# Attention row sums: TensorE broadcast of the reciprocals, or two DMAs through a row in DRAM

## Chip, cores and metric

One Trainium2 chip, one of its cores. The time is device microseconds of one execution; lower is better. A comparison by several rounds gives an interval. All data are in float32 except a few 0/1 and mask matrices.

## What is computed

Two transformer layers over `x` of shape (2, 1024, 256), batch 2, sequence 1024, width 256. What matters here is the causal attention of each layer:

```
s = einsum(q, k) - 1e30 * (i < j)
p = softmax(s, axis=-1)
o = einsum(p, v)
x = x + gate * (o @ w_o)
```

Layer 0 has 16 heads of width 128 in 4 groups that share keys and values. Layer 1 is a low-rank (latent) attention, 16 heads, whose values are 64 wide in the latent space. Layer norms and a small feed-forward lie between the two; after layer 1 comes a router with 64 experts.

The softmax is not normalised before it is used. The kernel multiplies the exponentials into the values first and scales the product by the reciprocal of the row sum afterwards.

## The kernel before, in words

Both layers run the same loop: 4 groups of 4 heads, for each group 2 batch rows, so 8 passes a layer (`n = g * B + b`). A pass handles 8 query tiles of 128 queries (`TT = 8`). `attention_steps` writes the order of one pass out by hand as a list of steps; TensorE, ScalarE and VectorE each walk it (`ACT_STEPS` and `DVE_STEPS` are the same list with the copies of turned tiles moved ahead). Iteration `i` of the list holds the scores of query tile `i` and, between them, the work on tile `i - 1`:

- **S**: scores of one head into a PSUM buffer `sco` (lines 442 to 452); VectorE takes the negated row maximum (line 917), ScalarE the exponentials into `Pr`, with the row sum in `rsum` (line 724). Two buffers `sco` alternate. **N** is the same for the first tile of the next pass.
- **T**: turns a 128x128 block of the exponentials for all four heads (line 490); even ones are copied to SBUF by ScalarE (742), odd ones by VectorE (938). At the first T of a tile VectorE makes the reciprocals of the four row sums, one `[128, 4]` instruction into `rinv` (line 935).
- **A**: adds values times turned exponentials into `OTp` (lines 501 and 505). Its result is transposed: partitions are value columns, the free axis is (head, query).
- **R**: therefore the reciprocals are wanted along the free axis, the same on every partition. TensorE makes that from `rinv` by products with the identity, into the PSUM bank `mis` (lines 513 and 516; in layer 1 two heads share the free axis, one on partitions 0 to 63 and one on 64 to 127). ScalarE copies it to `Rs` (line 746), and VectorE multiplies `OTp` by `Rs` into `OTs` (line 943).
- **O**: the output projection of the tile (line 525), into the same bank `mis`; VectorE adds it to `X` (line 947). It stands in the next iteration, behind the first S and the T steps that follow it.
- **P**: projections of the next heads (436, 438), also into `mis`; ScalarE copies them (730) and GpSimd applies the rotary embedding (1235 to 1241).

A tile `t` has `t + 1` T steps, as many A steps and one R, in the order T, T, A, T, A, ..., A, R, A. So R is the last step but one of each tile, and its product is needed when the last A is done. Because `mis` serves R, O and P by turns, TensorE waits in front of each for the reader of the one before (lines 461 to 468).

The SyncE queue (SP, lines 290 to 360) issues the loads. During attention it has little to do: the next group's `WQ` (line 316) and `WOr` (318) three times, layer 1's `rope` and `kcs` (321, 322) and the shared weights `sw13` and `sw2` (324, 325).

Of the kernel before, what the change touches and what calls it, by code (L numbers as in the profile page):

```python
# [30 lines left out]
MOD_ROWS = ((0, 2), (0, 5), (1, 2), (1, 5), (1, 3), (1, 4))  # L31

AHEAD = 2
PLACES5 = ((1, 2), (2, 1), (2, 2), (5, 1), (5, 2), (6, 1), (6, 2), (7, 1), (TT, 0), (TT, 1))
PLACES4 = ((1, 2), (2, 1), (5, 1), (5, 2), (6, 1), (6, 2), (TT, 0), (TT, 1))

# [78 lines left out]
def program(nc, a, out):  # L115
    with ExitStack() as ctx:
# [4 lines left out]
            return ctx.enter_context(nc.semaphore(name))  # L121

        hd = nc.dram_tensor("h_rows", (B * T + P, M), F32, kind="Internal").ap()
        accd = [nc.dram_tensor(f"routed_sum_{u}", (B * T + P, M), F32, kind="Internal").ap() for u in range(2)]

        X = sb("X", [P, NT, M])
# [121 lines left out]

        LNS = {}
        for ph in "ABCD":  # L250
            names = ["stats", "var", "std", "ready", "turned", "hT"]
            names += ["xn"]
            names += ["mm", "used"] if ph != "D" else []
            names += ["free"] if ph == "A" else []
            LNS[ph] = {k: sem(f"{k}_{ph}") for k in names}
# [3 lines left out]
        AT = {}  # L259
        for L in (0, 1):  # L260
            names = ["wos", "vs", "proj", "pc", "ropem", "qk", "scores", "nmax", "exp", "turn", "ptA", "ptV", "av", "rinv", "rt",
                     "rs", "ot", "op", "xadd"]
            names += ["wq", "wo"] if L == 0 else ["wqs"]
            AT[L] = {k: sem(f"{k}_L{L}") for k in names}
        s_hrow, s_hp = sem("h_rows_made"), sem("h_row_parts")
# [23 lines left out]
        @block.sync  # L289
        def _(sp):  # L290
            sp.dma_start(cT[:], a["cT"]).then_inc(s_wm, 16)
            sp.dma_start(wmod[:, 0], a["wmod"][:, 0]).then_inc(s_wm, 16)
            sp.dma_start(X[:], xv).then_inc(s_x, 16)
            for t, n in ((ident, "ident"), (identb, "identb"), (maskb, "maskb"), (trib, "trib"), (onesb, "onesb"), (iota, "iota"),
                         (padid, "padid"), (tokid, "tokid"), (rope, "rope0"), (Wv, "wv")):
                sp.dma_start(t[:], a[n]).then_inc(s_c, 16)
            sp.dma_start(wmod[:, 1], a["wmod"][:, 1]).then_inc(s_w1, 16)
            sp.dma_start(wqu, a["wqu"]).then_inc(s_w1, 16)
            sp.dma_start(wku, a["wku"]).then_inc(s_w1, 16)
            sp.dma_start(wvu, a["wvu"]).then_inc(s_w1, 16)  # L300
            sp.dma_start(wo1, a["wo1"]).then_inc(s_w1, 16)
            sp.dma_start(Wq1[:, :, KVR:D], a["wqr"]).then_inc(s_w1, 16)
            for t, n in ((Wff, "wff"), (Wdown, "wdown"), (gateT, "gateT")):
                sp.dma_start(t[:], a[n]).then_inc(s_sw, 16)
            sp.dma_start(sc_bc[:], a["ffs"].to_broadcast([P, M])).then_inc(s_sw, 16)
            sp.dma_start(qw_bc[:], a["qw"].to_broadcast([P, QR])).then_inc(s_sw, 16)
            sp.dma_start(kvw_bc[:], a["kvw"].to_broadcast([P, KVR])).then_inc(s_sw, 16)

            s = AT[0]
            np_ = NPROJ[0]  # L310
            sp.dma_start(WQ, a["wq"][0]).then_inc(s["wq"], 16)
            sp.wait_ge(s_cw, 1)
            sp.dma_start(WOr, a["wo0"][0]).then_inc(s["wo"], 16)
            with sp.Fori(1, G) as g:
                sp.wait_ge(s["proj"], g * (2 * B * np_))
                sp.dma_start(WQ, a["wq"][g]).then_inc(s["wq"], 16)
                sp.wait_ge(s["wos"], g * B)
                sp.dma_start(WOr, a["wo0"][g]).then_inc(s["wo"], 16)

            sp.wait_ge(s["qk"], 2 * np_ * B * G)  # L320
            sp.dma_start(rope, a["rope1"]).then_inc(s_rope1, 16)
            sp.dma_start(kcs, a["kcs"]).then_inc(s_rope1, 16)
            sp.wait_ge(AT[1]["qk"], 2 * NPROJ[1] * B * G)
            sp.dma_start(sw13, a["sw13"]).then_inc(s_sws, 16)
            sp.dma_start(sw2, a["sw2"]).then_inc(s_sws, 16)

            sp.wait_ge(AT[1]["xadd"], B * G * TT + 1)
            for u in range(RING):
                sp.dma_start(ring[:, u, :], a["we"][u]).then_inc(s_ew[u], 16)
                sp.dma_start(ring2[:, u, :], a["we2"][u]).then_inc(s_ew[u], 16)  # L330

            sp.wait_ge(s_zero, 1)
            sp.dma_start(hd[B * T:B * T + P, :], zero).then_inc(s_pad, 16)
            for u in range(2):
                sp.dma_start(accd[u].rearrange("(t p) m -> p t m", p=P), zero.unsqueeze(1).to_broadcast([P, NT + 1, M])).then_inc(s_pad, 16)

            with sp.Fori(0, NT // 2) as it:
                for u in range(2):
                    sp.wait_ge(s_hrow, it * 2 + (u + 3))
                    sp.dma_start(hd[bass.ds((it * 2 + u) * P, P), :], hrow[:, u, :]).then_inc(s_hst[u], 16)  # L340
            with sp.Fori(1, E // RING) as r:
                for u in range(RING):
                    sp.wait_ge(s_y, (r - 1) * RING + (u + 1))
                    sp.dma_start(ring[:, u, :], a["we"][r * RING + u]).then_inc(s_ew[u], 16)
                    sp.dma_start(ring2[:, u, :], a["we2"][r * RING + u]).then_inc(s_ew[u], 16)
            for u in range(2):
                sp.wait_ge(s_add[u], 16 * (E // 2))
            for c in range(OUT_PARTS):
                w = slice(c * OUT_TILES, (c + 1) * OUT_TILES)
                for u, dst in enumerate((accs, zall)):  # L350
                    sp.dma_start(dst[:, w, :], accd[u][w.start * P:w.stop * P, :].rearrange("(t p) m -> p t m", p=P))\
                      .then_inc(s_ew[c], 16)
            for c in range(OUT_PARTS):
                w = slice(c * OUT_TILES, (c + 1) * OUT_TILES)
                sp.wait_ge(s_fin, c + 1)
                sp.dma_start(ov[:, w, :], X[:, w, :]).then_inc(s_out, 16)
            sp.wait_ge(s_out, 16 * OUT_PARTS)
            for u in range(2):
                sp.wait_ge(s_hst[u], 16 * (NT // 2) + 16)
            sp.wait_ge(s_pad, 48)  # L360
# [3 lines left out]
        def _(pe):  # L364
# [61 lines left out]
            def attention(L):  # L426
# [27 lines left out]
                def group(g, b, last):  # L454
# [1 line left out]
                    before = n * (2 * np_) + np_  # L456
                    user = ("O", TT - 1, -1)
                    for kind, i, j, c in STEPS[L]:
                        if kind == "P" and c >= np_ and last:
                            continue  # L460
                        if kind in "ROP":
                            if user[0] == "O":
                                pe.wait_ge(s["xadd"], (n + user[2]) * TT + (user[1] + 2))
                            elif user[0] == "R":
                                pe.wait_ge(s["rs"], n * TT + (user[1] + 1))
                            else:
                                pe.wait_ge(s["pc"], before + (user[1] + 1))
                            user = (kind, c if kind == "P" else i, 0)
# [226 lines left out]
        def _(act):  # L695
# [23 lines left out]
            def attention(L):  # L719
# [12 lines left out]
                def group(g, b, last):  # L732
                    n = g * B + b
                    before = n * (2 * np_) + np_
                    for kind, i, j, c in ACT_STEPS[L]:
                        if kind == "P" and not (c >= np_ and last):
                            projected(b if c < np_ else 1 - b, i, j, before + c)
                        elif kind == "S" or kind == "N" and not last:
                            exponent(n + (kind == "N"), i, j, c)
                        elif kind == "T" and c % 2 == 0:  # L740
                            act.wait_ge(s["turn"], n * TURNS + (c + 1))
                            af(PTs[:, 0, :], ptp[0][:, :], ACT.Copy).then_inc(s["ptA"], 1)  # L742
                        elif kind == "R":
                            act.wait_ge(s["rt"], n * TT + (i + 1))
                            w = HG * P if L == 0 else 2 * P
                            af(Rs[:, 0:w], mis[:, 0:w], ACT.Copy).then_inc(s["rs"], 1)  # L746

# [113 lines left out]
        def _(v):  # L861
# [9 lines left out]
            def statistics(ph, rows_made=False):  # L871
# [11 lines left out]
                ve.tensor_scalar(t16[:, 3, :], t16[:, 2, :], LN_EPS, None, ALU.add).then_inc(s["var"], 1)  # L883
                v.wait_ge(s["std"], 1)
                link(ve.reciprocal(t16[:, 2, :], t16[:, 4, :]))
                ve.scalar_tensor_tensor(t16[:, 1, :], t16[:, 0, :], -0.5, t16[:, 2, :], ALU.mult, ALU.mult).then_inc(s["ready"], 1)
                v.wait_ge(s["ready"], 1)

            def normalise(ph, t, u):
                s = LNS[ph]  # L890
# [21 lines left out]
            def attention(L):  # L912
# [12 lines left out]
                def group(g, b, last=False):  # L925
                    n = g * B + b
                    for kind, i, j, c in DVE_STEPS[L]:
# [10 lines left out]
                                ve.tensor_copy(PTs[:, 1, :], ptp[1][:, :]).then_inc(s["ptV"], 1)  # L938
                        elif kind == "R":
                            v.wait_ge(s["av"], n * TT + (i + 1))  # L940
                            v.wait_ge(s["rs"], n * TT + (i + 1))
                            w = HG * P if L == 0 else 2 * P
                            ve.tensor_tensor(OTs[:, 0:w], OTp[:, 0:w], Rs[:, 0:w], ALU.mult).then_inc(s["ot"], 1)  # L943
                        elif kind == "O":
# [508 lines left out]
```

## Time and profile before

| what | value |
|---|---|
| runs of the kernel before | 2384.51, 2387.02, 2388.81 us |
| median | 2387.02 us |
| span of the profiled execution, first to last instruction | 2383.3 us |
| mean granted TensorE clock | 0.956 |
| TensorE busy | 2135.0 us of the span |
| VectorE, ScalarE, GpSimd busy | 1032.6, 895.9, 1011.2 us |
| attention of layer 0, of layer 1 | about 103 to 1066 us, about 1178 to 1945 us of the span |

Of the profiled execution the span is shown; its own end-to-end time is not listed apart, and the three runs lie 1.2 to 5.5 us above that span. The busy times are averages over stages that have different limits, so the chain of work that ended last says more: it is followed back from the last instruction, at each step to whatever released it. PE is TensorE's product, PEld its weight load, DVE VectorE, ACT ScalarE, POOL GpSimd, SP SyncE; "issue" is time in which an engine waited for nothing that the profile shows. In the trace one R of layer 0 is 4 matmul records and one of layer 1 is 8, and an A is two records in layer 0 and four in layer 1.

### The profile page before, as it was taken

What the parts mean: (1) busy time and instruction counts of PE and PEld (TensorE: products, weight loads), DVE (VectorE), ACT (ScalarE), POOL (GpSimd) and SP (SyncE); (2) the same over time, 40 slices, a digit from 0 to 9 for tenths busy, and PEclk for the clock granted to TensorE, in tenths of its full rate; (3) what the DMA queues carried; (4) which work ended last, traced back from release to release, by engine and by line L of the source; (5) the groups of instructions that cost most, each with busy time, mean ns of one, the idle gap of its engine ahead of it and who ended that gap; (6) DMA issues with size and microseconds to landing.
All of it is one profiled execution on the core that took longest, in us unless ns stands there. A gap on an engine that the chain in (4) does not pass through costs nothing.

```text
span 2383.3 us, 32442 instructions
## 1 busy us (share of the span) xinstructions
PE 2135.0 (90%) x10544; PEld 1327.4 (56%) x10544; DVE 1032.6 (43%) x2066; ACT 895.9 (38%) x2179; POOL 1011.2 (42%) x905
## 2 busy tenths in 40 slices
PE   7799999999999999986699999999999987878884
PEld 4555555555555555554355555555555556756562
DVE  4533333333334343446544344444444457832223
ACT  2143434343333333335444444444444432223321
POOL 1344444444344444302633535335443313366663
PEclk9799999999999999998799999999999998989887
DMA  6000000000000000000000000000000031058786
GB/s 216 9 1 1 21 1 1 1 20 1 1 1 20 1 1 1 27 1 0 1 1 1 1 1 1 1 1 1 1 1 1 21 112 60 16 145 206 200 199 162
DMA packets 47537, 86.69 MB, mean 36 GB/s; under 512 B 7872, under 2 KB 34496, under 8 KB 46784
## 3 DMA queue, kind: packets, MB, share of 16 engines
q1 hardware_dynamic: 35136, 68.30, 8.8%
q0 software_dynamic: 12288, 16.79, 4.0%
q8 instruction: 83, 1.36, 0.2%
q14 instruction: 30, 0.25, 0.0%
HBM read 67.89 MB, written 17.17 MB: 36 GB/s over the span
## 4 chain that ended last, share of the span: by engine, by line
PE 73%; issue 8%; DVE 7%; POOL 6%; DMA 3%; ACT 2%; SPq 1%; DVEq 0%; POOLq 0%; ACTq 0%
PE sco L451 21%; PE ps L490 11%; PE ps L501 10%; PE ps L525 7%; PE ps L505 6%; PE ps L436 6%; POOL routed_sum L1355 3%; PE ps L438 2%; PE ps L412 2%; DMA big<-h_rows,tokc 1%; DVE nmax L917 1%; PE ps L516 1%; PE ps L513 1%; POOL big L1343 1%; PE sco L452 1%
## 5 line engine op out<-in xcount | busy, mean ns | idle before, releaser
L724 ACT ACTIVATE big<-sco,nmax 128x896 f32<-128x896 f32 (+7 forms) x512 | 378.3, 739 | 335.7 <-DVE nmax L917 332.8
L1235 POOL TENSOR_TENSOR rtv<-big,att 128x512 f32<-128x512 f32 (+1 forms) x134 | 170.7, 1274 | 737.1 <-ACT big L730 725.2
L917 DVE TENSOR_REDUCE nmax<-sco 128x1 f32<-128x896 f32 (+7 forms) x512 | 383.3, 751 | 192.2 <-PE sco L452 190.7
L938 DVE COPY PTs<-ps 128x512 f32<-128x512 f32 x288 | 199.2, 692 | 609.5 <-PE ps L490 609.5
L490 PE MATMUL ps<-ident,big 128*128 128x128 f32 x2304 | 344.3, 278 | 27.8 <-ACT big L724 27.8
L490 PEld LDWEIGHTS ps<-ident,big 128*128 128x128 f32 x2304 | 253.9, 141 | 199.4 <-issue 149.5
L742 ACT ACTIVATE PTs<-ps 128x512 f32<-128x512 f32 x288 | 172.1, 597 | 451.0 <-PE ps L490 448.8
L451 PE MATMUL sco<-hT,big 128*128 128x512 f32 (+3 forms) x768 | 305.9, 509 | 18.2 <-issue 16.3
L501 PE MATMUL ps<-PTs,att 128*128 128x512 f32 x576 | 299.3, 601 | 0.0
L451 PEld LDWEIGHTS sco<-hT,big 128*128 128x128 f32 x768 | 134.8, 192 | 158.3 <-issue 144.9
L451 PE MATMUL sco<-big 128*128 128x512 f32 (+3 forms) x512 | 193.5, 482 | 14.9 <-issue 14.1
L525 PE MATMUL ps<-att,OTs 128*128 128x256 f32 x768 | 188.1, 381 | 12.4 <-DVE OTs L943 12.4
L505 PE MATMUL ps<-PTs,att 128*64 128x256 f32 x1152 | 185.0, 400 | 0.2 <-POOL att L1256 0.2
L1241 POOL TENSOR_TENSOR big<-rtv 128x512 f32<-128x512 f32 (+1 forms) x134 | 171.2, 1277 | 10.5
L1239 POOL TENSOR_TENSOR rtv<-big,att 64x512 f32<-64x512 f32 (+1 forms) x134 | 171.0, 1276 | 10.5
L1237 POOL TENSOR_TENSOR rtv<-big,att 64x512 f32<-64x512 f32 (+1 forms) x134 | 170.5, 1273 | 10.5
L451 PEld LDWEIGHTS sco<-big 128*128 128x128 f32 x512 | 96.7, 194 | 121.6 <-issue 114.3
L525 PEld LDWEIGHTS ps<-att,OTs 128*128 128x128 f32 x768 | 135.9, 190 | 35.4 <-issue 13.4
L436 PE MATMUL ps<-hT,att 128*128 128x512 f32 x308 | 145.7, 595 | 7.5 <-ACT Rs L746 6.0
L730 ACT ACTIVATE big<-ps 128x512 f32<-128x512 f32 x134 | 80.0, 597 | 165.6 <-PE ps L436 127.1
L943 DVE TENSOR_TENSOR OTs<-ps,Rs 128x512 f32<-128x512 f32 (+1 forms) x128 | 71.4, 558 | 149.9 <-PE ps L501 78.6
L664 PEld LDWEIGHTS sco<-big,att 128*128 128x128 f32 (+1 forms) x768 | 102.0, 209 | 25.6 <-issue 25.3
(195 smaller groups left out, 2699.3 us busy)
## 6 DMA issues: line engine op xcount, KB each, us to landing
att<-in_we SPq DMA_DIRECT2D x64, 496.0 KB, 3.7
routed_sum<-big SPq DMA_DIRECT2D x2, 2176.0 KB, 16.2
vbig<-routed_sum SPq DMA_DIRECT2D x8, 512.0 KB, 7.3
big<-in_wmod SPq DMA_DIRECT2D x2, 1536.0 KB, 8.3
att<-in_we SPq DMA_DIRECT2D x64, 48.0 KB, 4.0
att<-in_wq SPq DMA_DIRECT2D x4, 640.0 KB, 4.6
h_rows<-big SPq DMA_DIRECT2D x17, 128.0 KB, 1.7
X<-in_x SPq DMA_DIRECT2D x1, 2048.0 KB, 12.1
```

The costliest lines, as they stand in the source:

```text
L436: last = mm(o, WQ[:, k, m, :], hT[:, k, cols], start=(k == 0), stop=(k == KT - 1))
L451: mm(o[:, c0:c1], QT[:, j, i * P:(i + 1) * P], k_rhs, start=True, stop=(c1 < w))
L490: last_ = tr(ptp[c % 2][:, h * P:(h + 1) * P], Pr[:, i % 2, h, j * P:(j + 1) * P], ident[:])
L501: last_ = mm(OTp[:, :], Vs[:, j, :], PTs[:, c % 2, :], start=(j == 0), stop=(j == i))
L505: last_ = mm(OTp[half * 64:half * 64 + 64, 0:256], Vs[:, j, 0:KVR], pt[:, half], start=(j == 0), stop=(j == i))
L525: last_ = mm(mis[:, 0:M], OTs[:, h * P:(h + 1) * P], WO[:, h, :], start=(h == 0), stop=(h == nh - 1))
L724: af(Pr[:, i % 2, j, 0:(i + 1) * P], sco[c % 2][:, 0:(i + 1) * P], ACT.Exp, bias=nmax[:, c % 2:c % 2 + 1], accum_out=rsum[:, i % 2, j:j + ...
L742: af(PTs[:, 0, :], ptp[0][:, :], ACT.Copy).then_inc(s["ptA"], 1)
L917: ve.tensor_reduce(nmax[:, c % 2:c % 2 + 1], sco[c % 2][:, 0:(i + 1) * P], AX.X, ALU.max, negate=True).then_inc(s["nmax"], 1)
L938: ve.tensor_copy(PTs[:, 1, :], ptp[1][:, :]).then_inc(s["ptV"], 1)
L1239: gp.tensor_tensor(r[mid:P, 1, :], q[lo:mid], rope[lo:mid, 1, w], ALU.mult).then_inc(s["ropem"], 1)
L1241: gp.tensor_tensor(q[lo:P], r[lo:P, 0, :], r[lo:P, 1, :], ALU.add).then_inc(s["qk"], 1)
```

## The change

For query tiles 0 and 1 (`NEAR = 2`) R stays as it was. For tiles 2 to 7 TensorE's R and ScalarE's copy go. SyncE waits for the reciprocals, stores `rinv` as a row of 512 numbers in a DRAM buffer (one of two, by the tile's parity), waits until the row has landed, and loads the row to every partition of `Rs`. In layer 1 both steps are two DMAs, one for each half of the partitions. VectorE's multiplication waits for the load in place of ScalarE's copy. The other loads of SyncE are put in between the rows at fixed places. Besides, a semaphore of the layer norm is replaced by a counter that existed.

```diff
+NEAR = 2
+FAR = TT - NEAR
...
+        rd = nc.dram_tensor("inverse_sums", (2, HG * P), F32, kind="Internal").ap()
...
+            def rows_across(L, n, i):
+
+                s, far = AT[L], n * FAR + (i - NEAR)
+                sp.wait_ge(s["rinv"], n * TT + (i + 1))
+                row = rd[i % 2:i % 2 + 1, :].rearrange("o (h q) -> o h q", h=HG)
+                with nc.allow_non_contiguous_dma("one column of sums to a row"):
+                    if L == 0:
+                        sp.dma_start(row.rearrange("o h q -> q (o h)"), rinv[:, i % 2, :]).then_inc(s["rd"], 16)
+                    else:
+                        for half in range(2):
+                            sp.dma_start(row[:, 2 * half:2 * half + 2, :].rearrange("o h q -> q (o h)"),
+                                         rinv[:, i % 2, half:HG:2]).then_inc(s["rd"], 16)
+                parts = 1 if L == 0 else 2
+                sp.wait_ge(s["rd"], far * (16 * parts) + 16 * parts)
+                for half in range(parts):
+                    w = HG * P // parts
+                    sp.dma_start(Rs[half * 64:half * 64 + P // parts, 0:w],
+                                 rd[i % 2:i % 2 + 1, half * w:half * w + w].to_broadcast([P // parts, w])).then_inc(s["rb"], 16)
+
+            def group(L, g, b):
+                for i in range(NEAR, TT):
+                    rows_across(L, g * B + b, i)
+
             with sp.Fori(1, G) as g:
+                group(0, g - 1, 0)
+                rows_across(0, (g - 1) * B + 1, NEAR)
                 sp.wait_ge(s["proj"], g * (2 * B * np_))
                 sp.dma_start(WQ, a["wq"][g]).then_inc(s["wq"], 16)
                 sp.wait_ge(s["wos"], g * B)
                 sp.dma_start(WOr, a["wo0"][g]).then_inc(s["wo"], 16)
...
+                for i in range(NEAR + 1, TT):
+                    rows_across(0, (g - 1) * B + 1, i)
+            group(0, G - 1, 0)
+            for i in range(NEAR, TT):
+                rows_across(0, G * B - 1, i)
+                if i == NEAR + 1:
+                    sp.wait_ge(s["qk"], 2 * np_ * B * G)
+                    sp.dma_start(rope, a["rope1"]).then_inc(s_rope1, 16)
+                    sp.dma_start(kcs, a["kcs"]).then_inc(s_rope1, 16)
...
                     for kind, i, j, c in STEPS[L]:
-                        if kind == "P" and c >= np_ and last:
+                        if kind == "P" and c >= np_ and last or kind == "R" and i >= NEAR:
                             continue
...
-                        elif kind == "R":
-                            act.wait_ge(s["rt"], n * TT + (i + 1))
+                        elif kind == "R" and i < NEAR:
+                            act.wait_ge(s["rt"], n * NEAR + (i + 1))
                             w = HG * P if L == 0 else 2 * P
                             af(Rs[:, 0:w], mis[:, 0:w], ACT.Copy).then_inc(s["rs"], 1)
...
                             v.wait_ge(s["av"], n * TT + (i + 1))
-                            v.wait_ge(s["rs"], n * TT + (i + 1))
+                            if i < NEAR:
+                                v.wait_ge(s["rs"], n * NEAR + (i + 1))
+                            else:
+                                parts = 16 if L == 0 else 32
+                                v.wait_ge(s["rb"], (n * FAR + (i - NEAR)) * parts + parts)
```

In layer 1 SyncE runs the same rows for all passes, with `sw13` and `sw2` behind tile 3 of the last pass.

## Rows read from the trace of the kernel before

**Rows 1.** Page: busy time and share of the span, by engine.
```profile
PE 2135.0 (90%) x10544; PEld 1327.4 (56%) x10544; DVE 1032.6 (43%) x2066; ACT 895.9 (38%) x2179; POOL 1011.2 (42%) x905
```

**Rows 2.** Chain that ended last, layer 0, one pass: start us, us, what.
```profile
628.93 0.44 PE ps L513 x4
629.37 0.86 PE ps L501 x2
...
649.81 1.72 PE ps L436 x4
...
698.15 1.23 DVE nmax L917
```

**Rows 3.** The same chain, layer 1, the end of one pass and one line behind tile 2 of the next.
```profile
1559.93 0.59 PE ps L490 x4
1560.52 0.58 PE ps L505 x4
1561.10 0.46 PE ps L516 x8
...
1562.51 0.14 issue
...
1595.88 1.08 PE sco L451 x4
```

**Rows 4.** Groups by line and shape: count | busy us, mean ns of one | idle before.
```profile
L513 PE MATMUL ps<-ident,rinv 128*128 128x128 f32 x256 | 39.3, 277 | 0.0
L516 PE MATMUL ps<-ident,rinv 128*64 128x128 f32 x512 | 40.5, 280 | 0.0
```

**Rows 5.** VectorE in order of time, the reciprocals and multiplications of tiles 2 and 3, layer 0.
```profile
621.14 0.17 DVE L935 RECIPROCAL rinv<-rsum 128x4 f32<-128x4 f32 x1
630.27 0.69 DVE L943 TENSOR_TENSOR OTs<-ps,Rs 128x512 f32<-128x512 f32 x1 [0.61 <-PE ps L501]
630.88 0.17 DVE L935 RECIPROCAL rinv<-rsum 128x4 f32<-128x4 f32 x1
642.34 0.69 DVE L943 TENSOR_TENSOR OTs<-ps,Rs 128x512 f32<-128x512 f32 x1 [1.20 <-PE ps L501]
```

**Rows 6.** The same, layer 1, and the copy of a turned tile behind T of tile 7.
```profile
1560.56 0.69 DVE L938 COPY PTs<-ps 128x512 f32<-128x512 f32 x1 [1.73 <-PE ps L490]
...
1582.47 0.18 DVE L935 RECIPROCAL rinv<-rsum 128x4 f32<-128x4 f32 x1
1590.60 0.42 DVE L943 TENSOR_TENSOR OTs<-ps,Rs 128x256 f32<-128x256 f32 x1 [0.39 <-PE ps L505]
1591.20 0.18 DVE L935 RECIPROCAL rinv<-rsum 128x4 f32<-128x4 f32 x1 [0.17 <-ACT big L724]
1600.94 0.42 DVE L943 TENSOR_TENSOR OTs<-ps,Rs 128x256 f32<-128x256 f32 x1 [0.57 <-ACT Rs L746]
```

**Rows 7.** ScalarE in order of time, the end of one exponential, layer 1.
```profile
1594.89 0.19 ACT L724 ACTIVATION_READ_ACCUMULATOR big<-sco,nmax 128x1 f32 x1
```

**Rows 8.** DMA issues: what, queue, count, KB each, median us from issue to landing.
```profile
att<-in_wq SPq DMA_DIRECT2D x4, 640.0 KB, 4.6
h_rows<-big SPq DMA_DIRECT2D x17, 128.0 KB, 1.7
routed_sum<-big,tokc POOLq DMA_INDIRECT x64, 4.7
cT<-in_cT SPq DMA_DIRECT2D x1, 4.0 KB, 1.9
```

**Rows 9.** DMA in the first 2.2 us: share by 40 slices, and packets.
```profile
DMA  0000000000000000000000000000000012320100
...
DMA packets 137, 0.00 MB, mean 2 GB/s; under 512 B 137, under 2 KB 137, under 8 KB 137
```

**Rows 10.** SyncE's queue in order of time: start us, us, line, what.
```profile
738.09 0.33 SPq L316 DMA_DIRECT2D att<-in_wq  x1
...
1946.76 0.43 SPq L330 DMA_DIRECT2D att<-in_we  x1
```

More of the change, by code:

```diff
@@ L250, in program @@
         for ph in "ABCD":
-            names = ["stats", "var", "std", "ready", "turned", "hT"]
+            names = ["stats", "var", "std", "turned", "hT"]
             names += ["xn"]
@@ L261, in program @@
             names = ["wos", "vs", "proj", "pc", "ropem", "qk", "scores", "nmax", "exp", "turn", "ptA", "ptV", "av", "rinv", "rt",
-                     "rs", "ot", "op", "xadd"]
+                     "rs", "ot", "op", "xadd", "rd", "rb"]
             names += ["wq", "wo"] if L == 0 else ["wqs"]
@@ L318, in _ @@
                 sp.dma_start(WOr, a["wo0"][g]).then_inc(s["wo"], 16)
[L320 to L325, printed above, removed]
+                for i in range(NEAR + 1, TT):
[7 more added lines that the diff above has]
+                    sp.dma_start(kcs, a["kcs"]).then_inc(s_rope1, 16)
+            with sp.Fori(0, G - 1) as g:
+                for b in range(B):
+                    group(1, g, b)
+            group(1, G - 1, 0)
+            for i in range(NEAR, TT):
+                rows_across(1, G * B - 1, i)
+                if i == NEAR + 1:
+                    sp.wait_ge(AT[1]["qk"], 2 * NPROJ[1] * B * G)
+                    sp.dma_start(sw13, a["sw13"]).then_inc(s_sws, 16)
+                    sp.dma_start(sw2, a["sw2"]).then_inc(s_sws, 16)
             sp.wait_ge(AT[1]["xadd"], B * G * TT + 1)
@@ L464, in group @@
                             elif user[0] == "R":
-                                pe.wait_ge(s["rs"], n * TT + (user[1] + 1))
+                                pe.wait_ge(s["rs"], n * NEAR + (user[1] + 1))
                             else:
@@ L885, in statistics @@
                 link(ve.reciprocal(t16[:, 2, :], t16[:, 4, :]))
-                ve.scalar_tensor_tensor(t16[:, 1, :], t16[:, 0, :], -0.5, t16[:, 2, :], ALU.mult, ALU.mult).then_inc(s["ready"], 1)
-                v.wait_ge(s["ready"], 1)
+                link(ve.scalar_tensor_tensor(t16[:, 1, :], t16[:, 0, :], -0.5, t16[:, 2, :], ALU.mult, ALU.mult))
             def normalise(ph, t, u):
```

## The prediction

> **What bounds the kernel now.** I read the busy shares first. TensorE is busy for 2135.0 us, 90% of the span, and no other engine passes 43% [rows 1]. That is an average, so next I read the chain of waits through the two attention stretches, pass by pass. It stays on TensorE from the end of a pass's first tiles to its end, with one exception: between tiles 6 and 7 it leaves TensorE for VectorE's maximum of the last score row, 1.23 us in the row shown, and the exponential behind it [rows 2]. TensorE then has idle time, and what it does there costs nothing. So an instruction taken from TensorE is worth its time in five of the six changed tiles, and nothing in the sixth. All 16 passes repeat this pattern; the last pass of layer 0 alone has tile 6 on the chain too.
>
> Then I read the changed instructions. An R shows as 39.3 us busy over 64 tiles in layer 0 and 40.5 us in layer 1 [rows 4], but these records overlap. On the chain an R is 0.44 us in layer 0 [rows 2] and 0.46 us in layer 1 [rows 3], and these are the prices I use. Last I read VectorE in order of time from each reciprocal to the multiplication that needs its result, since that stretch is what the two DMAs may take.
>
> **What is removed, by the chain.** Layer 0: 5 tiles x 8 passes x 0.44 = 17.6 us, and 0.4 us for tile 6 of the last pass. Layer 1: 5 x 8 x 0.46 = 18.4 us. One part comes back. R stood between the last two A steps, and the last A needs the copy of the last T. In layer 0 the A before it lasts 0.86 us [rows 2], longer than the copy's 0.69 us [rows 6], so nothing shows. In layer 1 that A lasts 0.58 us: T of tile 7 ends at 1560.52, the A at 1561.10, the copy at 1561.25 [rows 3, 6], so with a hand-over of 0.07 us (half of the 0.14 us that the chain shows as issue [rows 3]) the last A waits 0.2 us. I take 0.2 us for tile 7 and 0.1 us for tile 5, which has the same order: 8 x 0.3 = 2.4 us. In tiles 2 to 4 scores stand between T and the last A, or more A steps do. Sum: 17.6 + 0.4 + 18.4 - 2.4 = 34.0 us off the chain.
>
> ScalarE's 96 copies go as well. ScalarE is not on the chain in these tiles, so I count nothing; a gain from that side would let the exponentials start earlier and is kept for the low end. The waits on the bank `mis` that R caused are hidden now by the score steps around them, and I count nothing for those either.
>
> **What is added, and what hides it.** From the end of the reciprocal to the start of the multiplication, tile 2 has 630.27 - 621.14 - 0.17 = 8.96 us in layer 0 [rows 5] and 1590.60 - 1582.47 - 0.18 = 7.95 us in layer 1 [rows 6]. Tile 3 has 11.29 and 9.56 us, and the tiles behind it have longer rows of scores, so more. The other passes show the same to 0.02 us. Taking R out shortens each by 0.44, so tile 2 keeps 8.5 and 7.5 us.
>
> No DMA in the trace writes single numbers to DRAM, so the first DMA is bounded by neighbours. It writes 512 packets of 4 bytes, 32 on each of 16 engines. Below: a store of 128 rows of 1 KB lands after 1.7 us [rows 8]. Nearest in packet size: the load of `cT`, in packets under 512 bytes, lands after 1.9 us, and its 8 packets per engine (and the next load's first few) pass in six slices of 0.055 us, 0.33 us or 0.041 us each [rows 8, 9]. I take 1.9 us plus 24 more packets x 0.041 = 2.9 us, since size decides here and the store shows that writing to DRAM is not itself slow. Above: the accumulating scatter, which reads and rewrites 128 rows of DRAM, lands after 4.7 us [rows 8], 3.0 us more than the plain store for 8 packets per engine, 0.375 us a packet; 32 such packets would make 1.7 + 12.0 = 13.7 us. A gain is excluded.
>
> The second DMA loads 256 KB. Between 128 KB in 1.7 us and 640 KB in 4.6 us [rows 8] the straight line gives 1.7 + (128 / 512) x 2.9 = 2.4 us; those two are its bounds. With three hand-overs of 0.14 us, layer 0 takes 2.9 + 2.4 + 0.4 = 5.7 us. Layer 1 issues two DMAs in each step; an issue occupies the queue 0.43 us [rows 10], and I add one of them to the store (the packets are the same in all, so the transfer is not doubled) and let the other go under the load: 6.1 us. Against 8.5 and 7.5 us, 2.8 and 1.4 us are left. VectorE's new wait therefore passes at once, and it holds up neither the next reciprocal nor the next maximum, which stand behind it.
>
> The Trainium skill, "DMA: Bandwidth & Descriptors", section "Rules for kernel authors", speaks against this layout: a non-contiguous last dimension becomes one descriptor per element and should be rearranged to be contiguous; its "Specifications" add that transfers under 512 bytes are read, modified and written. Followed to the end, that puts the first DMA towards the scatter row, and the change on the slow side below.
>
> The moved loads: `WQ` is issued at 738.09 us in the pass where it is due [rows 10]. It would now follow tile 2's reciprocal by about 0.1 + 2.9 + 0.1 + 0.4 = 3.5 us and land 4.6 us later [rows 8], some 8 us behind that reciprocal. TensorE's first use is the projection of iteration 5; the same step of another pass begins at 649.81, 28.7 us behind tile 2's reciprocal [rows 2, 5]. `WOr` is needed a pass later, `rope`, `kcs`, `sw13` and `sw2` in later stages. Their landing falls ahead of tile 3's or tile 4's row, which have more room. I cost the moves at nothing; without that cover each would cost a landing of about 5 us, three times for `WQ`. GpSimd's queue is passed by none of this. The semaphore of the layer norm is exchanged for a counter: nothing.
>
> **Sum.** 2387.0 - 34.0 = 2353 us, as the median to compare; in the span, 2383.3 becomes about 2349. The median lies 3.7 us above the span shown.
>
> **Rivals.** First, **a late row in the short tiles**: the round trip is longer than the room but not by much. VectorE then blocks in its multiplication. The scores behind are protected for about 0.8 us, as the exponential that frees a score buffer ends at 1595.08 and the score that wants it starts at 1595.88 [rows 3, 7]. So tile 2 tolerates 9.3 us in layer 0 and 8.3 us in layer 1, tile 3 about 11.6 and 9.9 us. At 8.8 us in layer 0 and 9.2 us in layer 1, layer 1's tile 2 loses 0.9 us a pass, 7 us: 2360; at 9.7 and 10.1 us it is 0.4 + 1.8 + 0.2 = 2.4 us, 19 us: 2372. For it: the margin of 1.4 us rests on a write that no row shows. Against: it needs 3 us more than my sum.
>
> Second, **slower: the 4-byte writes go one by one through DRAM**. At 13.7 us for the store a round trip is 16.5 us, 17.0 us in layer 1. Late against the tolerances: 7.2 + 4.9 in layer 0, 8.7 + 7.1 in layer 1, together 27.9 us for a pass of each, x 8 = 223 us for tiles 2 and 3 alone. With 34 us gained: 2576 us, or more with the later tiles. It turns from gain to loss where the lateness of a pass of each layer reaches 34 / 8 = 4.2 us, at a round trip of about 10.3 us in layer 0, which is a store of 7.5 us. For it: the scatter row. Against: that scatter adds and carries 1 KB a packet, and the plain store shows no such price.
>
> Third, **the gain is taken up elsewhere**: the exponential of the last score row becomes what the next tile's first T waits for, in all tiles as it is before tile 7. Then next to nothing is left, about 2385 us. Against: only that hand-over shows on the chain.
>
> **How the numbers follow.** The forecast has 0.72, the late row 0.09, the taken-up gain 0.04, the slow writes 0.15. Only differences over 0.2% (4.8 us) can be told from no change. Faster: 0.72 + 0.09 = 0.81; same 0.04; slower 0.15. The likeliest gives 2353. The low end: all 96 tiles paid in full, 48 x (0.44 + 0.46) = 43 us, the earlier exponentials worth a little, and 2.5 us of spread of the runs: 2340. The high end takes in the late row and its neighbours up to 2376. The slow writes and the taken-up gain are left out, 0.19.
>
> **What would show it.** Right: the chain has no L513 or L516 in tiles 2 to 7, about 34 us less TensorE time on it, VectorE's multiplication still released by the last A, the store landing near 3 us and the load near 2.4 us, and passes shorter by about 2.2 us in both layers. Wrong: multiplications of tile 2 released by a DMA, with TensorE idle behind them; a store landing over 7 us; or `WQ` on the chain.

## The result and the profile after

The changed kernel is slower: 2557.75 us (median of 4, 2557.29 to 2559.04) beside 2385.77 us before (median of 4, 2377.56 to 2388.81). The ratio is 1.0733, with an interval of 1.0712 to 1.0753. The forecast was 2353 us, the range ended at 2376. (Before the prediction three runs of the kernel before were on record, with a median of 2387.02 us; the fourth took 2377.56.)

The page's chain of waits, by engine, for the kernel before, and by engine and by line for the change:

```profile
PE 73%; issue 8%; DVE 7%; POOL 6%; DMA 3%; ACT 2%; SPq 1%; DVEq 0%; POOLq 0%; ACTq 0%
```

```profile
PE 46%; DMA 30%; issue 8%; DVE 7%; POOL 4%; ACT 2%; SPq 2%; DVEq 0%; POOLq 0%; ACTq 0%
DMA inverse_sums<-rinv 18%; PE sco L493 12%; DMA Rs<-inverse_sums 8%; PE ps L543 7%; PE ps L532 6%; PE ps L478 5%; PE ps L567 5%; POOL routed_sum L1400 3%; PE ps L547 2%; PE ps L454 2%; DMA big<-h_rows,tokc 1%; PE ps L480 1%; DVE nmax L958 1%; DVE OTs L988 1%; POOL big L1388 1%
```

TensorE held 73% of the chain before and holds 46% now. The store of the row (`inverse_sums<-rinv`) alone has 18% of the span, its load 8%. The chain in order of time (start us, us, what) shows how, at tiles 2 and 3 of a pass of layer 0:

```profile
649.40 0.88 PE ps L543 x2
...
650.99 0.18 DVE rinv L976
651.19 9.33 DMA inverse_sums<-rinv
660.54 5.41 DMA Rs<-inverse_sums
...
666.58 0.18 DVE rinv L976
666.78 9.53 DMA inverse_sums<-rinv
676.32 5.29 DMA Rs<-inverse_sums
681.63 0.70 DVE OTs L988
```

On this chain no TensorE work stands between the reciprocals of tiles 2 and 3: reciprocal, store, load, the head of the multiplication, and the next reciprocal. R itself (L513 and L516 before, L555 and L558 now) is gone from tiles 2 to 7, as it should be. VectorE in order of time, the same stretch and three lines of layer 1, answers to rows 5 and 6:

```profile
650.99 0.17 DVE L976 RECIPROCAL rinv<-rsum 128x4 f32<-128x4 f32 x1
665.97 0.69 DVE L988 TENSOR_TENSOR OTs<-ps,Rs 128x512 f32<-128x512 f32 x1 [6.55 <-DMA Rs<-inverse_sums]
666.58 0.17 DVE L976 RECIPROCAL rinv<-rsum 128x4 f32<-128x4 f32 x1
681.63 0.69 DVE L988 TENSOR_TENSOR OTs<-ps,Rs 128x512 f32<-128x512 f32 x1 [3.89 <-DMA Rs<-inverse_sums]
682.24 0.17 DVE L976 RECIPROCAL rinv<-rsum 128x4 f32<-128x4 f32 x1
...
1682.18 0.42 DVE L988 TENSOR_TENSOR OTs<-ps,Rs 128x256 f32<-128x256 f32 x1 [2.05 <-DMA Rs<-inverse_sums]
...
1703.29 0.18 DVE L976 RECIPROCAL rinv<-rsum 128x4 f32<-128x4 f32 x1
1717.62 0.42 DVE L988 TENSOR_TENSOR OTs<-ps,Rs 128x256 f32<-128x256 f32 x1 [6.58 <-DMA Rs<-inverse_sums]
```

Before, the last A released the multiplication (in the row of layer 1's tile 3 it was ScalarE's copy); now a DMA releases it, after 6.55 us of idle VectorE. From the end of tile 2's reciprocal to its multiplication it takes 14.81 us in layer 0 and 14.15 us in layer 1, where 8.96 and 7.95 us had been enough [rows 5, 6]. So each tile whose own work is shorter than the round trip is stretched to it: reciprocal to reciprocal 15.59 us for tile 2 of layer 0 and 15.66 for tile 3, against 9.74 us in the rows for tile 2 before. In layer 1 the same happens to later tiles too: the line at 1682.18 is the multiplication of a tile 7, which waits for its load as well. Where the time went by layer: from its first to its last reciprocal layer 0 lasts 998.1 us for 934.0 (+64.1), layer 1 861.0 us for 757.5 (+103.5). That is 167.6 of the 173.9 us by which the span grew (2557.2 for 2383.3).

The DMA issues (count, KB each, median us from issue to landing) answer to rows 8:

```profile
Rs<-inverse_sums SPq DMA_DIRECT2D x48, 256.0 KB, 5.2
...
inverse_sums<-rinv SPq DMA_DIRECT2D x48, 2.0 KB, 9.5
```

I had put 2.9 us for the store and 2.4 us for the load. And the DMA view of the 10 us from 651.0 on, 0.2 us ahead of a store's issue, where each digit is a quarter of a microsecond, answers to rows 9:

```profile
DMA  0000450000000000000000000000000000000000
...
DMA packets 528, 0.00 MB, mean 0 GB/s; under 512 B 528, under 2 KB 528, under 8 KB 528
```

All 528 packets (the 512 numbers, and 16 more, as many as the semaphore rises by) have started and ended 1.5 us after the stretch's start, and then nothing moves for 8 us until the store counts as landed at 660.52. The packets are quicker than I had estimated: two slices, 0.5 us at most, hold them all, where 32 x 0.041 us makes 1.3. What is slow comes behind them, where the profile shows no DMA at work.

### The profile page after: what moved, and what is told of

Same layout as the page of the kernel before. It is cut to its first block, busy times and chain, and to the rows that moved or that the text cites. A ratio compares the mean times of both kernels' runs of the same rounds, so it can differ in the third digit from the quotient of the medians.

```text
span 2557.2 us, 31501 instructions
## 1 busy us (share of the span) xinstructions
PE 2156.1 (84%) x9968; PEld 1308.3 (51%) x9968; DVE 1027.9 (40%) x2066; ACT 855.2 (33%) x2083; POOL 1010.0 (39%) x905
## 4 chain that ended last, share of the span: by engine, by line
PE 46%; DMA 30%; issue 8%; DVE 7%; POOL 4%; ACT 2%; SPq 2%; DVEq 0%; POOLq 0%; ACTq 0%
DMA inverse_sums<-rinv 18%; PE sco L493 12%; DMA Rs<-inverse_sums 8%; PE ps L543 7%; PE ps L532 6%; PE ps L478 5%; PE ps L567 5%; POOL routed_sum L1400 3%; PE ps L547 2%; PE ps L454 2%; DMA big<-h_rows,tokc 1%; PE ps L480 1%; DVE nmax L958 1%; DVE OTs L988 1%; POOL big L1388 1%
## 5 line engine op out<-in xcount | busy, mean ns | idle before, releaser
L567 PE MATMUL ps<-att,OTs 128*128 128x256 f32 x768 | 219.3, 427 | 149.2 <-DVE OTs L988 149.0
L493 PE MATMUL sco<-hT,big 128*128 128x512 f32 (+3 forms) x768 | 322.4, 532 | 20.6 <-issue 17.2
L567 PEld LDWEIGHTS ps<-att,OTs 128*128 128x128 f32 x768 | 151.3, 211 | 185.8 <-issue 167.6
L493 PEld LDWEIGHTS sco<-hT,big 128*128 128x128 f32 x768 | 143.7, 204 | 169.1 <-issue 151.0
L493 PE MATMUL sco<-big 128*128 128x512 f32 (+3 forms) x512 | 195.6, 486 | 14.8 <-issue 14.1
L494 PE MATMUL sco<-maskb,identb 128*128 128x128 bf16 x512 | 115.4, 225 | 0.0
```

The lines of the kernel that those rows point to most:

```text
L493: mm(o[:, c0:c1], QT[:, j, i * P:(i + 1) * P], k_rhs, start=True, stop=(c1 < w))
L567: last_ = mm(mis[:, 0:M], OTs[:, h * P:(h + 1) * P], WO[:, h, :], start=(h == 0), stop=(h == nh - 1))
```

## The experiments

**Is it the number of small writes, or that they lie side by side?** Three theories for the 8 us. Count: each 4-byte write costs its time on its DMA engine, wherever it goes. Line: writes into one small piece of DRAM queue behind each other, different pieces side by side. Place: the whole 2 KB row takes writes one by one. The first experiment keeps all 512 packets and puts the numbers 512 bytes apart; the load then reads a fixed row of a weight.

```diff
-        rd = nc.dram_tensor("inverse_sums", (2, HG * P), F32, ...)
+        rd = nc.dram_tensor("inverse_sums", (2, HG * P, 128), F32, ...)
...
+                row = rd[i % 2, :, 0:1].rearrange("(h q) e -> q h e", h=HG)
...
-                                 rd[i % 2:i % 2 + 1, half * w:half * w + w].to_broadcast(...)
+                                 a["wff"][0:1].rearrange("o k m -> o (k m)")[:, half * w:half * w + w].to_broadcast(...)
```

> Each number is stored 512 bytes from the next, 512 packets of 4 bytes as in the change; the load reads a fixed row, so the output is not normalised by the row sums. Theory count (each small write to DRAM costs its time on its DMA engine wherever it goes): the store still lands after about 9.5 us. Theory line (writes that share a small piece of DRAM queue behind each other, different pieces side by side) and theory place (the whole 2 KB row is one place that takes the writes one by one): the store lands after 2 to 4 us.

Measured: 2355.95 us, 0.9895 of the kernel before (0.9876 to 0.9915; two runs, as in the next three experiments; what they rest on is the landing of the store, a median of 48 or 96). The DMA issues, and the DMA view of 2.3 us around one store:

```profile
Rs<-in_wff SPq DMA_DIRECT2D x48, 256.0 KB, 3.1
...
inverse_sums<-rinv SPq DMA_DIRECT2D x48, 2.0 KB, 1.8
```

```profile
DMA  0000000000000000288787200000000000000000
...
DMA packets 528, 0.00 MB, mean 1 GB/s; under 512 B 528, under 2 KB 528, under 8 KB 528
```

As many packets of the same size, and the store lands after 1.8 us. Count falls. The loss of 172 us is gone, and no multiplication of tiles 2 to 7 waits for a DMA. (The load is 2.1 us shorter here too, so the 172 us are not the store's alone.) The second experiment keeps the numbers side by side and stores a quarter of them:

```diff
+                    sp.dma_start(rd[i % 2:i % 2 + 1, 0:P].rearrange("o q -> q o"), rinv[:, i % 2, 0:1]).then_inc(s["rd"], 16)
```

> Stores the numbers of one head alone, 128 packets of 4 bytes side by side in 512 bytes, in one DMA in both layers; the load reads a fixed row, so the output is not normalised by the row sums. The packets of the change had passed 1.3 us after the issue, and 8.0 us of its 9.3 us came behind them. Theories count and place: a quarter of that remains, the store lands after 1.3 + 2.0 = 3.3 us. Theory line: as many writes fall into each 64 bytes as in the change, so it still lands after about 9.5 us.

Measured: 2404.91 us, 1.0101 (1.0080 to 1.0122). The DMA issues:

```profile
Rs<-in_wff SPq DMA_DIRECT2D x48, 256.0 KB, 3.9
...
inverse_sums<-rinv SPq DMA_DIRECT2D x96, 0.5 KB, 7.0
```

A quarter of the writes keeps 7.0 of the 9.5 us, far from the 3.3 us that place asks for. That lies nearer to line, though line alone said 9.5: a part of 2.5 us does depend on how many numbers are written at once. Two more distances between the numbers then ask how large such a piece is; the edit is the size of the last dimension of `rd`, 4 and 8 in place of 128.

> As the kernel that stores each number 512 bytes from the next, but 16 bytes apart: 512 packets of 4 bytes, 2 of them in each 32 bytes and 4 in each 64; the load reads a fixed row, so the output is not normalised by the row sums. At 512 bytes the store landed after 1.8 us, side by side after 9.5 us. If writes queue behind each other within 32 bytes (8 in the change, 7 behind the first, 1.1 us each): 1.8 + 1.1 = 2.9 us. If within 64 bytes (16 in the change, 0.5 us each): 1.8 + 3 x 0.5 = 3.3 us. If only within 16 bytes or less: 1.8 us.

> The same at 32 bytes: 1 write in each 32 bytes, 2 in each 64; the output is not normalised by the row sums. Queue within 32 bytes or less: 1.8 us. Within 64 bytes: 1.8 + 0.5 = 2.3 us.

Measured: 2365.05 us, 0.9933 (0.9915 to 0.9951), and 2362.70 us, 0.9923 (0.9906 to 0.9940). The store of layer 0 at 16 bytes, and at 32:

```profile
inverse_sums<-rinv SPq DMA_DIRECT2D x48, 2.0 KB, 3.0
```

```profile
inverse_sums<-rinv SPq DMA_DIRECT2D x48, 2.0 KB, 2.1
```

So 9.5, 3.0, 2.1 and 1.8 us at 4, 16, 32 and 512 bytes. It grows smoothly as the numbers move together. The values lie between those that a queue in 32 bytes (2.9, 1.8) and one in 64 (3.3, 2.3) would give, so the size of the piece stays open. So does the mechanism: that the cost comes and goes with the distance is shown, that writes queue behind each other is an inference from it, since the profile shows only the silence; nor did any run vary which DMA engines the neighbouring numbers pass through.

**Is the removed work worth what I summed?** Without the store, and with a load of the same shapes from a fixed row, only the removal of R and the cost of the load are left.

```diff
-                row = rd[i % 2:i % 2 + 1, :].rearrange("o (h q) -> o h q", h=HG)
...
-                sp.wait_ge(s["rd"], far * (16 * parts) + 16 * parts)
...
-                                 rd[i % 2:i % 2 + 1, half * w:half * w + w].to_broadcast(...)
+                                 a["wff"][0:1].rearrange("o k m -> o (k m)")[:, half * w:half * w + w].to_broadcast(...)
```

> Leaves out the store and the wait for it: SyncE loads Rs from a fixed row of a weight, in the same shapes, as soon as the reciprocals are there, so the output is not normalised by the row sums. My sum for the removed work says 34 us less than before, about 2352 us, if one load of any price up to 7 us is hidden. The rival that the removed TensorE time is taken up elsewhere says about 2381 us. On the load: if the 5.2 us of the changed kernel come from reading a row that was just written, a load from an old row lands after 2.4 to 3 us; if they come from 128 partitions that read one and the same address, it stays near 5 us.

Measured: 2358.76 us beside 2381.68, 0.9911 (0.9881 to 0.9941), a gain of 23 us with an interval of 14 to 28. Between the two values, nearer to mine, and short of it. The load from a fixed row lands after 3.1 us in layer 0. Pass by pass, from the reciprocal of tile 2 to that of the next pass, the gain is steadier than the whole time. The two reciprocals that close a pass before (they open at 621.14 and 1582.47 [rows 5, 6]), and the four that open and close one here:

```profile
740.76 0.17 DVE L935 RECIPROCAL rinv<-rsum 128x4 f32<-128x4 f32 x1
...
1678.41 0.18 DVE L935 RECIPROCAL rinv<-rsum 128x4 f32<-128x4 f32 x1
```

```profile
614.53 0.17 DVE L967 RECIPROCAL rinv<-rsum 128x4 f32<-128x4 f32 x1
...
732.52 0.17 DVE L967 RECIPROCAL rinv<-rsum 128x4 f32<-128x4 f32 x1
...
1569.10 0.18 DVE L967 RECIPROCAL rinv<-rsum 128x4 f32<-128x4 f32 x1
...
1664.11 0.18 DVE L967 RECIPROCAL rinv<-rsum 128x4 f32<-128x4 f32 x1
```

Before, a pass takes 740.76 - 621.14 = 119.62 us in layer 0 and 1678.41 - 1582.47 = 95.94 us in layer 1; here 117.99 and 95.01 us. That is 1.6 and 0.9 us a pass, 20.5 us in all, where I had summed 2.2 and 2.0 (and 0.4 once). In layer 0 tiles 2 to 5 give 0.36 to 0.51 us each from reciprocal to reciprocal, close to the 0.44 summed; tile 7 gives only 0.14 us, and tiles 6, 0 and 1 grow by about 0.1 us each, for reasons that no run here separates. More is missing in layer 1. The chain there (start us, us, what), at the end of tile 3 and at the end of the pass:

```profile
1584.42 0.06 DVE PTs L970
...
1585.03 0.82 DVE nmax L949
...
1586.82 1.56 PE sco L484 x4
...
1645.68 0.60 PE ps L523 x4
...
1646.30 0.70 DVE PTs L970
...
1647.05 0.68 PE ps L538 x4
...
1647.86 0.44 DVE OTs L979
```

and one line of the same chain before, behind those of rows 3:

```profile
1562.07 0.44 DVE OTs L943
```

At the end of the pass, T of tile 7 (L523) ends at 1646.28, VectorE's copy at 1647.00, and the last A (L538) starts at 1647.05. From T's start to the multiplication's start it is 1647.86 - 1645.68 = 2.18 us; with R in between it was 1562.07 - 1559.93 = 2.14 us [rows 3]. Nothing is saved. TensorE's idle time in front of that A is the 0.20 us that I had priced, but the A then lasts 0.68 us, where behind R (which ended at 1561.56) it had ended 0.41 us later. And at tile 3 the chain leaves TensorE for VectorE's copy and maximum and the exponential behind it: the score that follows R's old place waits 0.28 us for them now.

To see what layer 1's late tiles were worth, R goes back into tiles 5, 6 and 7 of layer 1 (`KEEP` names the tiles of a layer that keep R):

```diff
+KEEP = ((0, 1), (0, 1, 5, 6, 7))
...
-                        if kind == "P" and c >= np_ and last or kind == "R" and i >= NEAR:
+                        if kind == "P" and c >= np_ and last or kind == "R" and i not in KEEP[L]:
```

> As the kernel without a store (Rs from a fixed row, so the output is not normalised by the row sums in the changed tiles), but in layer 1 tiles 5, 6 and 7 keep R on TensorE and the copy on ScalarE. Without the store layer 1 lasted 751.9 us from its first to its last reciprocal, 757.5 before; my sum had said 16 us less. Theory: tiles 5 to 7 of layer 1 give nothing, because the last A then waits for the copy of the last T and tile 6's time is taken up by the exponential behind it; then layer 1 stays at 749 to 752 us with R back in these tiles. Rival: R costs its 0.46 us in tiles 5 and 7 as I had summed; then layer 1 is 7 us longer, about 758 us.

Measured: 2363.89 us, 0.9934 (0.9919 to 0.9948); layer 1 lasts 752.7 us, and a pass of it 1663.34 - 1568.22 = 95.12 us, beside 95.01 without these R:

```profile
1568.22 0.18 DVE L970 RECIPROCAL rinv<-rsum 128x4 f32<-128x4 f32 x1
...
1663.34 0.18 DVE L970 RECIPROCAL rinv<-rsum 128x4 f32<-128x4 f32 x1
```

Removing them is worth 0.1 us a pass, where the sum had 2 x 0.46 - 0.3 = 0.6 us for them. Reciprocal to reciprocal, tiles 5, 6 and 7 took 16.31, 17.09 and 15.65 us before, 15.50, 17.66 and 15.69 us without R, and 16.12, 17.15 and 15.69 us with it put back: of the 0.62 us that tile 5 gains, tile 6, behind which the chain goes through the exponential, gives back 0.51, and tile 7 gains nothing.

**A version that keeps the idea.** If writes side by side are the cost, the four numbers of a partition should be one packet. The row is then laid out by query and head, and VectorE reads it with a stride (`hq` are `OTs` and `OTp` seen by head and query).

```diff
-                row = rd[i % 2:i % 2 + 1, :].rearrange("o (h q) -> o h q", h=HG)
+                sp.dma_start(rd[i % 2:i % 2 + 1, :].rearrange("o (q h) -> q (o h)", h=HG), rinv[:, i % 2, :]).then_inc(s["rd"], 16)
+                sp.wait_ge(s["rd"], far * 16 + 16)
+                sp.dma_start(Rs[:, :], rd[i % 2:i % 2 + 1, :].to_broadcast([P, HG * P])).then_inc(s["rb"], 16)
...
+                                ve.tensor_tensor(hq[0], hq[1], Rs[:, :].rearrange("p (q h) -> p h q", h=HG),
+                                                 ALU.mult).then_inc(s["ot"], 1)
```

> Complete kernel. The row is laid out by query and then head, so that the four numbers of a partition are one packet of 16 bytes, 128 packets in 2 KB; the load brings the whole row to all partitions in one DMA, and VectorE reads it with a stride (in layer 1 in two instructions of 64 partitions). All three theories: a quarter of the writes, the store lands after about 3.3 us; round trip 3.3 + 5.2 + 0.4 = 8.9 us against 8.5 and 7.5 us of room for tile 2 and 0.8 us of tolerance, so layer 0 loses nothing and layer 1 some 0.6 us a pass: about 2360 us if VectorE's strided reading costs the same per element. Rival (the store's wait does not depend on the number of writes): it lands after 9.5 us and the time stays near 2557 us.

Measured: 2373.08 us, 0.9963 (0.9951 to 0.9976), faster than before by 0.4% and 13 us over the expectation. The DMA issues, and VectorE's multiplications by line and shape (count, busy us, mean ns):

```profile
Rs<-inverse_sums SPq DMA_DIRECT2D x96, 256.0 KB, 3.7
...
inverse_sums<-rinv SPq DMA_DIRECT2D x96, 2.0 KB, 1.4
```

```profile
L987 DVE TENSOR_TENSOR OTs<-ps,Rs 64x256 f32<-64x256 f32 x96 | 57.8, 602 | 14.2 <-PE ps L536 12.6
L981 DVE TENSOR_TENSOR OTs<-ps,Rs 128x512 f32<-128x512 f32 x48 | 51.4, 1071 | 36.7 <-PE ps L532 36.5
```

The store lands after 1.4 us and no multiplication waits for a DMA. (That is also less than the 3.0 us of 512 single numbers at the same distance of 16 bytes; whether the fewer packets or the larger ones do that, no run separates.) The strided multiplication is what I had hoped would cost the same: 1.07 us for 0.69 in layer 0, and twice 0.60 us for 0.42 in layer 1 [rows 5, 6]. One strided instruction in layer 1 tests that:

```diff
+                    for e in range(2):
+                        w = HG * P - 1
+                        sp.dma_start(Rs[64 * e:64 * e + 64, 0:w], rd[i % 2:i % 2 + 1, e:e + w].to_broadcast([64, w])).then_inc(s["rb"], 16)
```

> Complete kernel, as the one with packets of 16 bytes, but layer 1 loads the upper half of the partitions from one number further on, so that one strided multiplication serves both halves in place of two of 0.60 us each. If VectorE's 1.2 us a tile is what layer 1 lost against the kernels without collisions (757 us there against 749 us for its reciprocals, first to last), about 7 us come back: 2366 us beside 2382 before. Rival: the layer 1 loss comes from the longer load (3.7 us), and the time stays near 2373 us.

Measured: 2365.61 us beside 2381.20, 0.9932 (0.9920 to 0.9944). The 7 us came back. The load of layer 1 lands a little earlier as well, but no multiplication waited for it in either kernel. The multiplication:

```profile
L990 DVE TENSOR_TENSOR OTs<-ps,Rs 128x256 f32<-128x256 f32 x48 | 29.2, 609 | 13.6 <-PE ps L541 12.6
```

Last, the same with R back in tiles 5 to 7 of layer 1 (the edit is that of `KEEP` above):

> Complete kernel: packets of 16 bytes and the shifted load, with tiles 5 to 7 of layer 1 back on TensorE and ScalarE. Theory: those tiles gained nothing and paid for the strided multiplication (0.61 us for 0.42), so the time is the same as the 2366 us without this step or up to 4 us less. Rival: they gained 0.46 us each in tiles 5 and 7, and the time rises to about 2372 us.

Measured: 2363.11 us beside 2380.00, 0.9929 (0.9912 to 0.9945). The two intervals overlap almost wholly: no difference is shown between them, and the 2372 us of the rival is excluded. Both beat the kernel before by 0.7% and the change by about 7.5%.

## Why the prediction was wrong, step by step

- **What bounds the kernel.** Right for the kernel before: TensorE is the chain, R is on it, and the tile 6 exception holds (in layer 0 that tile takes 20.19 us before and 20.30 us without R). The reading of the room was 0.2 to 0.7 us too wide, which does not matter here. With the measured round trips from the reciprocal's end to the multiplication, 14.81 us (tile 2) and 14.88 us (tile 3) in layer 0, tolerances of 9.3 and 11.6 us give delays of 5.5 and 3.3 us; against the kernel without a store (9.38 and 11.63 us from reciprocal to reciprocal) the change shows 6.2 and 4.0 us. In layer 1, with 14.15 and 13.89 us, tolerances of 8.3 and 9.9 us give 5.9 and 4.0 us; measured 14.67 - 8.59 = 6.1 and 14.40 - 9.89 = 4.5 us.
- **The first DMA: the step that failed.** "I take 1.9 us plus 24 more packets x 0.041 = 2.9 us, since size decides here and the store shows that writing to DRAM is not itself slow." The packets pass faster than that. But the neighbour was chosen by the size of a packet, and what decides is where the packets go: 4-byte writes side by side land after 9.5 us, the same writes 512 bytes apart after 1.8 us. Neither neighbour row could show it, as `cT` is a load into SBUF and the store of rows has 1 KB to each packet. The upper bound from the scatter, 13.7 us, lies above the value, but it stood only behind the second rival, at 0.15, and outside the range; and its mechanism, a price for each small packet wherever it goes, is what the 1.8 us of the writes 512 bytes apart rule out. The Trainium skill, "DMA: Bandwidth & Descriptors", "Rules for kernel authors" (keep the last dimension contiguous), pointed the right way: 16-byte packets of the same row land after 1.4 us. The "Specifications" of the same page of the Trainium skill have transfers under 512 bytes read, modified and written; the 4-byte writes are under it at 1.8 us as at 9.5 us, so their size alone does not make the difference. And "Anatomy of one DMA — SWDGE (gpsimd) path" in the Trainium skill says, of DMAs that GpSimd issues, that the semaphore is not updated before the last byte is confirmed in the target memory; these stores are SyncE's, and the trace fits that without showing it: packets over in under a microsecond, and 8 us of silence behind them.
- **The second DMA.** 2.4 us forecast, bounds 1.7 and 4.6; measured 5.2 us, above both. From a fixed row it is 3.1 us; from a row that was just written in 16-byte packets 3.7 to 3.9 us; from a fixed row just behind side-by-side writes 3.9 us. So a part of the 5.2 us seems to come with the fresh row and a part with the writes before it. What the rest is, no run separates.
- **The removed work.** This term was mis-sized: 34 us summed, 23 us measured without a store (20.5 by passes). Layer 0 gave 1.6 us a pass for 2.2, layer 1 0.9 for 2.0. In layer 1 tiles 5 to 7 give 0.1 us a pass together, shown by putting R back. So the third rival, that the gain is taken up elsewhere, was true in part; I had dismissed it because only one hand-over showed on the chain, but the chain shows who came last, not how close the next one was.
- **VectorE's wait.** Forecast to pass at once; with the round trip as it is, VectorE waits and the next reciprocal and the next maxima stand behind it, as the second rival had it. That rival said 2576 us at a store of 13.7 us, and a turn from gain to loss at a round trip of 10.3 us; at 14.8 us the kernel takes 2558 us. That the two times lie so close is luck: with the measured round trips the rival's sum is 8 x (5.5 + 3.3 + 5.9 + 4.0) = 150 us late, 2503 us. Of the 55 us that are missing there, 11 are the removed work, 17 the too wide room (8 x 2.1 us), and a part lies in later tiles of layer 1, as the wait of its tile 7 shows.
- **The moved loads.** `WQ` lands after 7.3 us in place of 4.6, behind the row's load, and is nowhere on the chain: no cost shows, as said.

## What to carry to other kernels

A DMA's price is not the time of its packets: look in the DMA view for silence between the last packet and the landing, and when a transfer writes single numbers, ask how far apart in DRAM they land, not only how many there are. Let the innermost run of a store be as long as a partition's own data, and pay for the layout where there is room (here a stride in VectorE's read). When an instruction is taken off the critical engine, ask of each place what would be last next and by how little; and where a range's upper bound rests on a row of the trace, the cheaper row is no better evidence because it looks more like the new transfer.

## What the runs showed of the hardware

- 512 writes of 4 bytes to DRAM land after 9.5, 3.0, 2.1 and 1.8 us when they are 4, 16, 32 and 512 bytes apart; 128 side by side after 7.0 us; 128 packets of 16 bytes that fill the same 2 KB after 1.4 us. (Medians; those of 512 writes are layer 0's.)
- A broadcast load of 256 KB from one row lands after 3.1 us when the row is old, 3.7 to 3.9 us when it was just written in 16-byte packets, 5.2 us when it was just written in 4-byte packets.
- A multiplication on VectorE whose second operand steps by 16 bytes takes 1.07 us for 128x512 (0.69 us without the stride) and 0.61 us for 128x256 (0.42 us).
- An A of layer 1 lasts 0.68 us behind 0.20 us of idle TensorE; straight behind R it ended 0.41 us after R.
